# Second pass of a bilinear feature interaction: 16 more items turned and summed on GpSimd, first layer's weights split at the start

**Profiler page.** How to read it: one execution, slowest core, us unless ns; L and a number is a source line. 1 busy time by engine, 2 the same in 40 slices (tenths; PEclk the granted TensorE clock), 3 DMA queues, 4 the chain that set the end, 5 groups by cost and what they waited for, 6 DMA issues and landing times.

```text
span 339.6 us, 8253 instructions
## 1 busy us (share of the span) xinstructions
PE 308.9 (91%) x2828; PEld 197.6 (58%) x2828; DVE 242.3 (71%) x225; ACT 207.0 (61%) x1574; POOL 163.4 (48%) x173
## 2 busy tenths in 40 slices
PE   0149779989999999999999999999999999999997
PEld 0025445646666666665766666665665656577874
DVE  0014446978898899899867879889889988984010
ACT  1000001997998998998411069989999999950011
POOL 5777777777777777777737774000303202000000
PEclk9999999999999999999999999999999999999999
DMA  6512422434344344345324345404236311000000
GB/s 205 225 27 67 116 86 91 154 112 130 91 149 130 117 148 150 88 138 166 94 74 153 91 146 175 156 27 161 90 122 210 106 61 42 2 2 0 0 2 0
DMA packets 14616, 34.83 MB, mean 103 GB/s; under 512 B 4720, under 2 KB 4976, under 8 KB 14576
## 3 DMA queue, kind: packets, MB, share of 16 engines
q1 hardware_dynamic: 8880, 26.96, 23.2%
q0 software_dynamic: 5696, 7.35, 9.2%
HBM read 34.29 MB, written 0.00 MB: 101 GB/s over the span
## 4 chain that ended last, share of the span: by engine, by line
PE 81%; issue 1%; DVE 1%; ACT 1%; DVEq 0%
PE psum L440 38%; PE psum L465 19%; PE psum L452 12%; PE psum L420 3%; PE psum L516 2%; PE psum L508 2%; PE psum L510 2%; PE psum L509 2%; ACT b_prod L343 1%; DVE b_prod L385 1%; PE psum L523 1%; DVE prod L374 1%; PE psum L480 0%; ACT e_pairs L331 0%; DVE z_hi L390 0%
## 5 line engine op out<-in xcount | busy, mean ns | idle before, releaser
L374 DVE TENSOR_TENSOR prod<-psum,e_pairs 128x1024 f32<-128x1024 f32 x152 | 179.6, 1218 | 64.5 <-PE psum L440 64.1
L343 ACT ACTIVATE b_prod<-b_prod 128x64 f32<-128x64 f32 x768 | 184.0, 242 | 16.0 <-DVE b_prod L385 15.5
L440 PE MATMUL psum<-e_pairs,weights 64*128 64x256 f32 x1216 | 155.0, 392 | 6.2 <-ACT e_pairs L331 3.2
L440 PEld LDWEIGHTS psum<-e_pairs,weights 64*128 64x128 f32 x1216 | 116.1, 190 | 51.6 <-issue 37.6
L343 ACT ACTIVATION_READ_ACCUMULATOR b_prod<-b_prod 128x1 f32 x768 | 144.4, 188 | 0.0
L311 POOL DMA_INDIRECT gathered<-in_tbl,ids_sb x128 | 120.8, 944 | 43.1 <-issue 38.4
L465 PE MATMUL psum<-prod,sel_sb 128*32 128x256 f32 x1216 | 77.5, 385 | 4.3 <-DVE prod L374 4.3
L331 ACT COPY e_pairs<-psum 128x256 f32<-128x256 f32 (+1 forms) x27 | 12.7, 470 | 80.5 <-PE psum L420 80.5
L385 DVE TENSOR_TENSOR b_prod<-psum,kept 128x1024 f32<-128x1024 f32 x48 | 58.4, 1216 | 4.3 <-PE psum L452 4.3
L465 PEld LDWEIGHTS psum<-prod,sel_sb 128*32 128x32 f32 x1216 | 34.0, 110 | 44.3 <-DVE prod L374 21.9
L452 PE MATMUL psum<-weights,e_pairs 64*128 64x512 f32 x192 | 50.8, 604 | 0.0
(11 more groups left out here) (26 smaller groups left out, 63.7 us busy)
## 6 DMA issues: line engine op xcount, KB each, us to landing
weights<-in_chunks SPq DMA_DIRECT2D x50, 512.0 KB, 3.3
gathered<-in_tbl,ids_sb POOLq DMA_INDIRECT x128, 2.7
w_raw<-in_w POOLq DMA_DIRECT2D x4, 512.0 KB, 4.6
kept<-in_tbl,ids_sb POOLq DMA_INDIRECT x32, 2.6
w_sb<-in_w SPq DMA_DIRECT2D x1, 512.0 KB, 3.9
ids_sb<-in_idx SPq DMA_DIRECT2D x1, 80.0 KB, 1.9
ident_sb<-in_ident SPq DMA_DIRECT2D x1, 64.0 KB, 2.2
z_cols<-in_dense SPq DMA_DIRECT2D x1, 32.0 KB, 4.1
```

Of the source, the lines that this page charges most:

```text
L343: last = nc.scalar.activation(part, part, ACT.Copy, accum_out=z_cols[:, bt, col + x:col + x + 1])
L374: nc.vector.tensor_tensor(prod[:, f % PROD_RING].rearrange("q o j b -> q j o b"), u, e, ALU.mult)\
L440: last = nc.tensor.matmul(psum[:, item_bank(n) + o, HALF * j:HALF * (j + 1)], weights[rows, ring, at + P * j:at + P * (j + 1)], e_pairs[ro ...
```

**Old kernel.**

- median of 3 executions: 340.85 us (340.8 to 341.27)
- the profiled execution: 341.4 us, its span 339.6 us
- TensorE (PE) busy: 308.9 us, 91%
- VectorE (DVE) busy: 242.3 us, 71%
- ScalarE (ACT) busy: 207.0 us, 61%
- GpSimd (POOL) busy: 163.4 us, 48%
- chain that ended last: PE 81%, of it 38% in the products (L440), 19% in the sums over partitions (L465), 12% in the turned products (L452)

**Task.**

```python
B, N, E = (1024, 40, 64)              # the batch here is 512
P = N * (N - 1) // 2
...
    p = inputs[:, rowidx]
    q = inputs[:, colidx]
    out = jnp.einsum('bie,fie,bif->bi', p, param, q)
...
    e = jnp.stack([tbl_0[ids[:, 0]], ...], axis=1)
    z = _L0_rec_ref(e, L0_rec_param)
    z = z.reshape(z.shape[0], -1)
    h = jnp.concatenate([z, dense_ctx], axis=1)
    h = jnp.maximum(h @ W_top1 + b_top1, 0.0)
    h = jnp.maximum(h @ W_top2 + b_top2, 0.0)
    y = h @ W_top3
```

**Change tried.** In the second pass 16 plain items become turned items of a new kind "G" (8 groups of four fields, two items each). VectorE multiplies them as it does the B items; GpSimd sums them along the free axis, two items at a time, by halving: 64 to 32 to 16 and so on, seven instructions for two items. In the first pass the same 16 are plain items "X" with a region of the sum's bank to themselves, which VectorE sets to zero where the two regions' blocks overlap. The rows of four more couples are kept in the second pass; the rings of gathered rows and of `b_prod` are shorter (10 to 8, 4 to 3). The weights of the first layer are loaded at the start, behind the first chunk of weights and ahead of the others, into the space of `g_prod`; ScalarE makes `w1_hi` and VectorE `w1_lo`, as the first steps of their lists. The items of B are spread a little wider over the second pass. GpSimd's folds stand between its gathers, and the order of the blocks in the first layer changes. The number of items (100 a pass), of chunks of weights (50) and of blocks of the first layer (7) stays.

```diff
-ROW_COUPLES = 4
-FIRST_B, LAST_B = 14, 94
-def items_of_a_pass():
+G_GROUPS = [(4, 0), (5, 0), (6, 0), (8, 4), (10, 4), (12, 4), (14, 4), (16, 4)]
+KEPT, KEPT_LAST = 4, 8
+B_RANGES, G_RANGE = [(14, 94), (6, 98)], (3, 93)
...
+def even(at, taken, total, first, last):
+    return taken < total and (last - first) * taken <= total * (at - first)
+def items_of_a_pass(p):
     f = []
     for c in range(1, COUPLES):
-        turned = [m + x for group, m in B_GROUPS if group == c for x in range(4)]
+        turned = [m + x for group, m in B_GROUPS + G_GROUPS if group == c for x in range(4)]
+        if p == 0:
+            f += [("X", (c, m, x)) for group, m in G_GROUPS if group == c for x in range(2)]
...
+    g = [("G", (c, m, i)) for c, m in G_GROUPS for i in range(PASS_BT)] if p else []
+    total, items, come, bs, gs = len(f) + len(b) + len(g), [], 0, 0, 0
+    for at in range(total):
+        if even(at, gs, len(g), *G_RANGE) and g[gs][1][0] <= come + 2:
+            items.append(g[gs])
+            gs += 1
+        elif even(at, bs, len(b), *B_RANGES[p]) and b[bs][1][0] <= come + 2 * p:
+            items.append(b[bs])
+            bs += 1
+        else:
+            items.append(f.pop(0))
+        come = max(come, last_couple(items[-1]))
     return items
...
-WEIGHT_RING, G_RING, PROD_RING, B_RING = 6, 10, 7, 4
+WEIGHT_RING, G_RING, PROD_RING, B_RING, FOLD_RING = 6, 8, 7, 3, 4
...
+GATHER_LEAD = 30
...
+def slots_of(n):
+    if kind(n) == "F":
+        return ALL[n][1]
+    c, m, x = ALL[n][1]
+    return (c, c, m + x, m + x), (c, c, m + x + 2, m + x + 2)
...
+    steps, groups, taken, done, late, turned = [("W", c) for c in range(W1_CHUNKS)], 0, 0, 0, [], 0
     for n in range(ALL_ITEMS):
-        if n >= W1_AT and n % 10 == 0 and (n - W1_AT) // 10 < W1_CHUNKS:
-            steps.append(("W", (n - W1_AT) // 10))
...
+            elif groups == len(GROUPS) and turned < len(TURNS) and n >= TURNS[turned][2] + 8:
                 steps.append(("C", turned))
                 turned += 1
...
+        kept_last = sb("kept_last", [P, PASS_BT, 2 * (KEPT_LAST - KEPT) * EMB])
         gathered = sb("gathered", [P, G_RING, PASS_BT, 2 * EMB])
...
+        w1_raw = g_prod[:].rearrange("p x o j f -> p x (o j f)")
+        w2_sb = e_pairs[:, 8:8 + H1 // P, batch_half(0)]
...
                     sp.dma_start(sel_sb[:], sel).then_inc(sel_in, 16)
+                    for x in range(W1_CHUNKS):
+                        sp.dma_start(w1_raw[:, x, :], w1[:, x, :]).then_inc(w1_in[x], 16)
...
+                if c == CHUNKS[0] + WEIGHT_RING:
+                    sp.wait_ge(u_done, ITEMS)
+                    sp.wait_ge(prod_done, ITEMS)
+                    sp.dma_start(w2_sb, w2).then_inc(mlp_in, 16)
...
-            for c in range(2):
-                pool.dma_start(w1_raw[:, c, :], w1[:, c, :]).then_inc(w1_in[c], 16)
-            for c in range(W1_CHUNKS):
-                pool.wait_ge(w1_hi_done, c + 1)
-                nc.gpsimd.tensor_tensor(w1_lo[:, c, :], w1_raw[:, c % 2, :], w1_hi[:, c, :].bitcast(f32), ALU.subtract)\
-                  .then_inc(w1_lo_done, 1)
-                if c + 2 < W1_CHUNKS:
-                    pool.wait_ge(w1_lo_done, c + 1)
-                    pool.dma_start(w1_raw[:, c % 2, :], w1[:, c + 2, :]).then_inc(w1_in[c % 2], 16)
...
+            def fold(g):
+                at = PASS_BT * g % FOLD_RING
+                part = g_prod[:, at:at + PASS_BT].rearrange("q i o j f -> q (i o j) f")
+                pool.wait_ge(prod_done, OF["G"][PASS_BT * g + 1] + 1)
+                for step in range(FOLDS - PASS_BT):
+                    size = EMB >> (step + 1)
+                    if step:
+                        pool.wait_ge(folded, FOLDS * g + step)
+                    nc.gpsimd.tensor_tensor(part[:, :, 0:size], part[:, :, 0:size], part[:, :, size:2 * size], ALU.add)\
+                      .then_inc(folded, 1)
+                pool.wait_ge(folded, FOLDS * g + FOLDS - PASS_BT)
+                for i in range(PASS_BT):
+                    to = g_cols[:, i, :].rearrange("q (j o r) -> q o j r", j=2, o=2)[:, :, :, 4 * g:4 * g + 4]
+                    pair = g_prod[:, at + i].rearrange("q o (j r) f -> q o j r f", j=2)
+                    nc.gpsimd.tensor_tensor(to, pair[:, :, :, :, 0], pair[:, :, :, :, 1], ALU.add).then_inc(folded, 1)
+            g = 0
+            for n in range(PASSES * COUPLES):
+                need = min(x for x in range(ALL_ITEMS) if group_at(x) >= GROUP_OF[n])
+                free = STEPS.index(("T", buffer_free(n))) if buffer_free(n) is not None else 0
+                while g < len(G_GROUPS) and (STEPS.index(("M", OF["G"][PASS_BT * g + 1])) < free
+                                             or OF["G"][PASS_BT * g + 1] + GATHER_LEAD < need):
+                    fold(g)
+                    g += 1
+                gather(n)
+            for x in range(g, len(G_GROUPS)):
+                fold(x)
...
                 elif what == "W":
-                    act.wait_ge(w1_in[n % 2], 16 * (n // 2 + 1))
-                    nc.scalar.copy(w1_hi[:, n, :], w1_raw[:, n % 2, :]).then_inc(w1_hi_done, 1)
+                    act.wait_ge(w1_in[n], 16)
+                    nc.scalar.copy(w1_hi[:, n, :], w1_raw[:, n, :]).then_inc(w1_hi_done, 1)
...
+            nc.vector.memset(psum[:, Z_BANK, z_region(OF["X"][0])], 0.0).then_inc(z_fresh, 1)
             for what, n in STEPS:
...
-                    e = kept[:, bt:bt + 1, P * m:P * (m + 4)].to_broadcast([P, 2, 4 * P])
-                    nc.vector.tensor_tensor(b_prod[:, b % B_RING].rearrange("q o j f -> q o (j f)"), psum[:, u:u + 2, :], e,
-                                            ALU.mult).then_inc(prod_done, 1)
...
+                    if kind(n) == "B":
+                        to = b_prod[:, b % B_RING]
+                        if b >= B_RING:
+                            dve.wait_ge(summed, b - B_RING + 1)
+                    else:
+                        to = g_prod[:, b % FOLD_RING]
+                        if b >= FOLD_RING:
+                            dve.wait_ge(folded, FOLDS * ((b - FOLD_RING) // PASS_BT + 1))
+                    u = item_bank(n)
+                    e = kept[:, PASS_BT * p + i:PASS_BT * p + i + 1, :] if m < KEPT else kept_last[:, i:i + 1, :]
+                    nc.vector.tensor_tensor(to.rearrange("q o j f -> q o (j f)"), psum[:, u:u + 2, :],
+                                            e.to_broadcast([P, 2, 4 * P]), ALU.mult).then_inc(prod_done, 1)
...
+                    following = [x for x in OF[kind(n)] if x > n][:1]
+                    if following and following[0] in ZEROED:
+                        dve.wait_ge(z_lo_done, ended(n))
+                        nc.vector.memset(psum[:, Z_BANK, at], 0.0).then_inc(z_fresh, 1)
+                elif what == "W":
+                    dve.wait_ge(w1_hi_done, n + 1)
+                    nc.vector.tensor_tensor(w1_lo[:, n, :], w1_raw[:, n, :], w1_hi[:, n, :].bitcast(f32), ALU.subtract)\
+                      .then_inc(w1_lo_done, 1)
...
-            order = [*range(ZF, ZB), *range(ZF)]
+            order = [ZA, *range(ZF - 1), *range(ZA + 1, ZB), ZX, ZF - 1]
```

More of the change, by code:

```diff
@@ L68, in places @@
+LISTS = [items_of_a_pass(p) for p in range(PASSES)]
+ITEMS = len(LISTS[0])
+ALL = LISTS[0] + LISTS[1]
+ALL_ITEMS = len(ALL)
+OF = {k: [n for n in range(ALL_ITEMS) if ALL[n][0] == k] for k in "FXBG"}
+SUMS = [n for n in range(ALL_ITEMS) if ALL[n][0] in "FX"]
+NF = len(OF["F"]) // PASSES
+CHUNK = 8
+def places(items):
+    place, groups, fill, holes = [], {}, 0, []
+    for kind, x in items:
+        size = 2 if kind in "FX" else 4
+        if kind in "BG" and x[:2] in groups:
             place.append(groups[x[:2]])
-        elif kind == "F" and hole is not None:
-            place.append(hole)
-            hole = None
+        elif size == 2 and holes:
+            place.append(holes.pop(0))
@@ L77, in places, with chunk_of, z_row @@
             fill += size
-            if kind == "B":
+            if kind in "BG":
                 groups[x[:2]] = place[-1]
[L80 to L90, removed]
+    assert not holes
+    return place, -(-fill // CHUNK)
+PLACE, CHUNKS = zip(*(places(x) for x in LISTS))
+ALL_CHUNKS = sum(CHUNKS)
+def chunk_of(n):
+    p = n // ITEMS
+    return sum(CHUNKS[:p]) + PLACE[p][n % ITEMS] // CHUNK
+FIRST_USE = [min(n for n in range(ALL_ITEMS) if chunk_of(n) == c) for c in range(ALL_CHUNKS)]
+LAST_USE = [max(n for n in range(ALL_ITEMS) if chunk_of(n) == c) for c in range(ALL_CHUNKS)]
 Z_WINDOWS = 16
+ZF = -(-NF // Z_WINDOWS)
+ZX = ZF
+ZA = ZF + 1
 DENSE_COL = 16 * len(B_GROUPS)
+FOLDS = 7
 ZC = -(-(DENSE_COL + DENSE) // P)
-ZB = ZF + ZC
+ZB = ZA + ZC
 W1_CHUNKS = -(-ZB // 2)
+assert 2 * len(G_GROUPS) == Z_WINDOWS
 def pair_index(i, j):
     return i * (2 * FIELDS - i - 1) // 2 + j - i - 1
-def z_row(t, half):
-    return P * (t // 64) + 32 * (t % 4) + 2 * ((t % 64) // 4) + half
+def z_row(window, j, o, half):
+    return 32 * (2 * j + o) + 2 * window + half
```

(56 more changed lines are left out.)

212 lines of the change are left out of this document (105 added, 107 removed).

**Estimate beforehand.** The prediction took TensorE to bound the second pass, with VectorE nearly level. Its terms, 8.4 - 3 - 0.4, gave a gain of 5 us and a time of 335.9 us, range 332.5 to 339.8 us.

**Outcome.** The edit cost 0.52% of the run time.

The kernel after the change took 343.16 us (median of 20 executions, 340.65 to 344.3), beside 340.8 us before (20 executions, 340.24 to 342.39). The ratio is 1.0052, with a 95% interval of 1.0033 to 1.0072: 0.5% slower, where 335.9 us were forecast. The profiled execution took 343.85 us, its span is 342.0 us.

The account below looks back on a forecast made before the run.

Parts of the forecast that it names:

- TensorE sets the pace in the second pass, and 16 sums of 0.48 us go: Second pass on TensorE: busy all 70 us of the window 230 to 300 us; removing 16 item sums saves 7.6 us.
- The product costs 0.91 us plain and 0.86 us turned, 0.8 us more gain: TensorE's products in the second pass: 16 items turned from plain cost 0.86 instead of 0.91 us, gaining 0.8 us.
- VectorE is nearly level with TensorE, and three slots lie between: 3 us off: Second pass: VectorE's load of 126 us against TensorE's 129 us makes TensorE wait in places, taking 3 us off the gain.
- The forecast's bound: Largest gain on TensorE in the second pass: 8.4 us, leaving it about 129 us for the pass.
- The early weights cost 0 to 1 us, since the gathers are what is waited for: Kernel start: 2 MB of weights and their split delay first copies, but the gather catch-up absorbs it; cost 0 to 1 us.
- The forecast's strongest case for a slower kernel: Kernel start: early loads delay first rows and weights by 16 us, a third absorbed, 10 us stay, ending at 343 us.
- GpSimd's fold takes 5 to 8 us and fits: GpSimd in the second pass: eight folds, at most 64 us, fit beside its remaining gathers into 137 us.

**Why the prediction was wrong.**

The change made the kernel 2.4 us slower (343.16 against 340.8 us), where 5 us of gain were forecast. The main cause is a term that the forecast put at nothing: the order of the work in the first pass, which it never looked at. The new items moved the boundaries of the blocks of sums, so that a session of three sums stood right ahead of one turned item, where a session of two had stood one item earlier. The turned item reached ScalarE 0.9 us later, ScalarE's next copy of a transposed couple came later, TensorE waited 2.38 us for it instead of 1.26 us, and in the profiled execution its granted clock then stood at 0.50 from 73 to 79 us. With that one session of sums put back to two, and all else of the change kept, the kernel took 339.99 us, 3.2 us less and just faster than before.

- **TensorE sets the pace in the second pass, and 16 sums of 0.48 us go.** Right as far as it went. Three sums take 1.43 us before and after, and 190 matmul instructions are gone from the whole trace. The pass did get shorter, from 133.83 to 130.45 us, measured between the starts of its first and last product on VectorE.
- **The product costs 0.91 us plain and 0.86 us turned, 0.8 us more gain.** This term was wrong. An item costs TensorE 0.91 us as one of the first four between two sessions of sums and 1.1 us from the fifth on, whatever its kind. With 16 sums fewer and the sessions still three sums long, the runs of items between them got longer: by the list, 7 runs of five or more items in the pass before, 16 after. With the measured times of such runs the products take, as an estimate, about 96.6 us instead of 93.5 us, 3.1 us more where 0.8 us less were forecast. The 0.86 us was one interval of the chain taken for a constant of the kind; the next piece of the same chain is a plain item at the same 0.86 us:

```profile
296.16 0.86 PE psum L440 x8
```

- **VectorE is nearly level with TensorE, and three slots lie between: 3 us off.** The mechanism is right, and the size was about right too. With half of VectorE's work on all 40 turned items of the pass left out, and TensorE's list unchanged, the pass fell from 128.89 to 125.03 us. With shorter runs (sessions of two sums) and all work done, the first 95 items of it took 2.0 us less, though the end of the pass took that back by another wait. The forecast's bound was 7.6 us of sums and 0.8 us of products, 8.4 us; against it the longer runs cost 3.1 us and the 0.8 us were not there, 3.9 us together. The profile books these waits as busy TensorE, so its 70 of 70 us busy did not show them before the change either.
- **Left out of the sum: couples needed sooner.** The turned items of couples 4 and 5 stand at the start of the second pass, and TensorE waited twice (0.72 and 0.68 us) for ScalarE's copies right behind the transposes. With the two transposes moved a few items ahead the pass was 1.54 us shorter. One such wait of 0.72 us later in the pass before is gone after the change. In the kernel before with one turned item moved one place later, where it is gone as well, the pass was 0.8 us shorter. With this, 8.4 - 3.9 - 1.5 + 0.8 = 3.8 us, and 3.4 us were measured.
- **The early weights cost 0 to 1 us, since the gathers are what is waited for.** Nearly right. The kernel before with only the early weights and the shorter rings took 341.93 us, 1.1 us more; its profile shows the delay at the start. The first rows of the tables landed later (5.1 instead of 2.6 us). The forecast's strongest case for a slower kernel, early loads of which 10 us stay, did not come: its 343 us were met, but by another cause.
- **GpSimd's fold takes 5 to 8 us and fits.** Right. A fold takes about 5.5 us (the groups of its seven steps add up to 44.3 us for eight), and GpSimd waits for VectorE, not VectorE for it.

The terms give 340.8 + 1.1 (start) - 3.4 (second pass) = 338.5 us; to the 343.16 us measured 4.7 us are left for the first pass. Putting the one session back removes 3.2 us. In that kernel, 4 of 10 executions still had a low mean clock and took 2 us more than the others (341.1 against 339.15 us). Those others are 0.6 us over the 338.5 us, and both kernels lose 0.59 us between items 60 and 70 of the first pass, where TensorE now waits 0.49 us for a product of VectorE and did not before.

The clock is about half of the loss that these three sums caused, and not all of it. Of 20 executions of the kernel after the change, 13 with a mean clock of 0.99 to 0.995 have a median of 343.54 us, and the 7 others, at 0.997 and 0.998, 341.34 us: 2.2 us for the fall. But these 7 are still 2.2 us slower than the 339.15 us of the executions without a fall in the kernel with the session put back; there the longer wait is paid and next to no fall. The kernel before, with only one turned item moved one place later, had a wait of 2.39 us in its profile and no fall; the wait cost 1.13 us in that execution. Five of its ten executions kept a clock of 1.0 and took 340.65 to 341.06 us; in the other five the clock was 0.988 to 0.995, and they took 342.82 to 344.53 us.

That the longer wait brings the fall about is likely for the kernel after the change, whose profile has the fall right behind it, but no run shows it. Low mean clocks also came with the short wait: in 4 of the 10 executions with the session put back, and in 5 of 23 of the kernel before. One was profiled, in the kernel with the session put back and half of VectorE's work on GpSimd's items left out. Its fall lay at 46 to 50 us, in the catch-up with the gathers, behind waits of at most 0.51 us. What decides whether the clock falls in a given execution stays open. The Trainium skill, "TensorE: Matmul & The Clock Gate", section "Part 1: The HAM clock gate", says that a monitor of TensorE's recent activity gates the clock, and that it runs freely and does not start anew with a kernel, so that one kernel has more or fewer slow matmuls from run to run. The two groups of executions of one program agree with that.

**What to carry to other kernels.**

When work is taken off the engine that sets the pace, list what stood between its other pieces. Here the sums were also the pauses in which VectorE caught up, and with fewer of them the runs of items grew past what three slots could hold, which gave back an estimated 3.1 of the 7.6 us that the sums had cost. A list made by a program moves everywhere when one kind of item is added, also in a pass that does the same arithmetic as before. So compare the two orders around every wait that the profile shows near a full engine: here one microsecond more of waiting cost that microsecond, and in most executions of the changed kernel a fall of the clock came with it that cost two more. And look at the times and clocks of many executions before giving a cause to a fall of the clock seen in one profile.

**What the hardware showed that was not expected.**

- After a wait of 2.38 us TensorE ran at the 1.2 GHz level for about 6 us; after waits of 1.26 and 1.23 us in the same place it did not, and after one of 2.39 us in another kernel it did not in the profiled execution either. In a third kernel it ran at that level for about 3.5 us with no wait over 0.51 us shortly before. Executions of the program with the wait of 2.39 us take either about 340.8 or about 343 us.
- An engine shown as busy for 20 of 20 us can be held by another one: runs of seven items took 7.00 us with VectorE at full work and 6.47 us with its work on turned items halved, and in neither did the profile book idle time on TensorE.
- The split of four items at 0.91 us and 1.1 us for each further one was the same for plain and turned items and for every order tried.
